# Graph attention on eight cores: the leaky line made in the take of the scores, and the sums turned by pairs of heads

### Which function is being tuned?

```python
h = jnp.maximum(_layernorm(x, axis=-1), 0.0)          # x: (8, 1024, 64), adj: (8, 1024, 1024), 0.8% ones
q, k, v = ((h @ W + b).reshape(b_, m, 8, 64) for W, b in ((Wq, bq), (Wk, bk), (Wv, bv)))
scores = jnp.einsum('bmhd,bnhd->bhmn', q, k) / 8.0
scores = scores + jnp.transpose(edge_bias[edges], (0, 3, 1, 2))
scores = jax.nn.leaky_relu(scores, 0.2)
scores = jnp.where(mask, scores, -1e9)                # mask = edges > 0
attn = jax.nn.softmax(scores, axis=-1)
out = jnp.einsum('bhmn,bnhd->bmhd', attn, v).reshape(b_, m, 512)
return x + out @ Wp + bp
```

### What does the change do?

The line. Before, y = max(s + shift, 5 s + bias) was made by GpSimd (line) and VectorE (bend). Now ScalarE makes relu of 4 times the biased score from the PSUM bank (lift), VectorE adds it to the score in the take and finds the row's extreme in the same instruction, and GpSimd subtracts the row's extreme in place. The bend and the shift arithmetic are gone, and the later stages lag one step less. The copies of the values and of the turned sums go from ScalarE to VectorE, and so does ScalarE's half of the 16-bit copies of the keys but for the first tile. The beta sums of the first half are made ahead of the loop.

The sums. Before, one 128x128 transpose turned the sums of a pair and left each group on its own half of the partitions, and the projection multiplied them by weights padded with zeros: 8 products with 128 columns moving. Now four matmuls with columns of the identity put even and odd heads on the two halves, and the projection is 2 x 4 products with 64 columns moving; the zeros aren't needed.

```diff
+LEAK = 0.2
-        KEYS_16, NATURAL, A_LINE, Y, TURN, PV, NORM, TURN_O, PROJECT = -3, 1, 2, 3, 4, 5, 6, 7, 8
+        KEYS_16, NATURAL, LINE, TURN, PV, NORM, TURN_O, PROJECT = -3, 1, 1, 3, 4, 5, 6, 7
             def line(p, u):
-                n, i = 2 * p + u, slot(p, u)
-                if n >= 4:
-                    pool.wait_ge(y_ready, n - 3)
-                pool.wait_ge(a_bias_ready, p // 2 + 1)
+                i = slot(p, u)
+                pool.wait_ge(scores_taken, 2 * p + u + 1)
                 pool.nop(nofuse=True)
-                nc.gpsimd.tensor_scalar(a_line[:, i % 4, :], w[:, i, :], 5.0, a_bias[:, i:i + 1], ALU.mult, ALU.add)\
-                    .then_inc(a_ready, 1)
+                nc.gpsimd.tensor_scalar(w[:, i, :], w[:, i, :], -1.0, top_neg[:, i:i + 1], ALU.mult, ALU.add)\
+                    .then_inc(y_ready, 1)
             def turn_o(p):
-                pe.transpose(turned_o, o_norm[:, p % 2].rearrange("p u d -> p (u d)"), ident[:, :]).then_inc(o_turned_done, 1)
+                for u in range(2):
+                    for a, rows in enumerate(both):
+                        last = pe.matmul(turned_o[rows, D * u:D * u + D], o_norm[:, p % 2, u, :],
+                                         ident[:, :].rearrange("p (c a q) -> p a c q", a=2, q=GQ)[:, a], start=True, stop=True)
+                last.then_inc(o_turned_done, 1)
             def project(n):
-                for h in range(H):
-                    last = pe.matmul(proj_bank, o_turned[:, n % 2, h].rearrange("p i q -> p (i q)"),
-                                     w_halves[:, h].rearrange("p u d -> p (u d)"), start=(h == 0), stop=(h == H - 1))
+                for u in range(2):
+                    for c in range(HP):
+                        last = pe.matmul(proj_bank[:, D * u:D * u + D], o_turned[:, n % 2, c, u].rearrange("p i q -> p (i q)"),
+                                         w_pairs[:, c], start=(c == 0), stop=(c == HP - 1))
+            def lift_scores(p, u):
+                if u == 0:
+                    if p % (PAIRS // 2) == 0:
+                        act.wait_ge(beta_ready, p // (PAIRS // 2) + 1)
+                    act.wait_ge(scores_ready, p + 1)
+                nc.scalar.activation(steep[:, p % 2, u, :], row_banks[p % 2][:, SLOTS * u:SLOTS * u + SLOTS], ACT.Relu,
+                                     bias=beta[:, p // PPT, u, p % PPT:p % PPT + 1], scale=1.0 / LEAK - 1.0)\
+                    .then_inc(scores_lifted, 1)
             def exp(p):
-                                     ACT.Exp, scale=0.8).then_inc(probs_ready, 1)
+                                     ACT.Exp).then_inc(probs_ready, 1)
             def take_scores(p, u):
-                    dve.wait_ge(scores_ready, p + 1)
-                nc.vector.tensor_scalar(w[:, i, :], row_banks[p % 2][:, SLOTS * u:SLOTS * u + SLOTS], 0.25, LEAST,
-                                        ALU.mult, ALU.max, accum_out=wmax[:, i:i + 1]).then_inc(scores_taken, 1)
+                    dve.wait_ge(scores_lifted, 2 * p + 2)
+                dve.nop(nofuse=True)
+                nc.vector.tensor_tensor_reduce(w[:, i, :], row_banks[p % 2][:, SLOTS * u:SLOTS * u + SLOTS], steep[:, p % 2, u, :],
+                                               -LEAK, -LEAST, ALU.add, ALU.min, top_neg[:, i:i + 1]).then_inc(scores_taken, 1)
-            def bend(p, u):
-                i = slot(p, u)
-                dve.wait_ge(a_ready, 2 * p + u + 1)
-                nc.vector.scalar_tensor_tensor(w[:, i, :], w[:, i, :], shift[:, i:i + 1], a_line[:, i % 4, :],
-                                               ALU.add, ALU.max).then_inc(y_ready, 1)
...
             def step(s):            # VectorE, after
+                p = pair(s, NORM)
+                if p is not None:
+                    invert(p)
+                    norm(p)
+                p = pair(s, TURN_O)
+                if p is not None:
+                    copy_o(p)
...                                 # mark, count_used, take_ranks as before
+                p = pair(s)
+                if p is not None:
+                    for u in range(2):
+                        take_scores(p, u)
+                p = pair(s, NATURAL)
+                if p is not None:
+                    copy_natural(p)
+                due = piece(s, KEYS_16)
+                if due is not None and due[1] % 2 == 0:
+                    copy_keys_16(*due)
```

More of the change, by code:

```diff
@@ L93, in preln_graph_attention @@
         pt = sb("pt", [P, 2, 2, 2, P], F32, fast)
-        a_line = sb("a_line", [P, 4, SLOTS], F32, fast)
         sel = sb("sel", [P, GPT, P], BF16, fast)
@@ L106, in preln_graph_attention @@
         o_norm = sb("o_norm", [P, 2, 2, D], F32, fast)
-        o_turned = sb("o_turned", [P, 2, H, 2 * PPT, GQ], F32, fast)
+        o_turned = sb("o_turned", [P, 2, HP, 2, 2 * PPT, GQ], F32, fast)
         beta_pick = sb("beta_pick", [P, M // 2 // GQ, GQ], F32, fast)
@@ L118, in preln_graph_attention @@
         mean_rep = sb("mean_rep", [P, P], F32, fast)
-        w_halves = sb("w_halves", [P, H, 2, D], F32, fast)
+        w_pairs = sb("w_pairs", [P, HP, D], F32, fast)
         w_sum = sb("w_sum", [P, D], F32, fast)
@@ L140, in preln_graph_attention @@
         joined = sb("joined", [P, BLOCKS, 2], F32, fast)
[L141 to L144, removed]
+        top_neg = sb("top_neg", [P, 2 * RING], F32, fast)
+        steep = sb("steep", [P, 2, 2, SLOTS], F32, fast)
         den_inv = sb("den_inv", [P, 2, 2], F32, fast)
@@ L207, in preln_graph_attention @@
             "heads_ready", "value_weights_ready", "w_sum_ready"))
-        heads_begun, halves_zero, halves_ready, warm_ready, q_full_ready = (sem(n) for n in (
-            "heads_begun", "halves_zero", "halves_ready", "warm_ready", "q_full_ready"))
-        t_16_copied = [sem(f"t_16_copied{i}") for i in range(2)]
+        heads_begun, pairs_ready, warm_ready, q_full_ready = (sem(n) for n in (
+            "heads_begun", "pairs_ready", "warm_ready", "q_full_ready"))
+        t_16_copied = [sem(f"t_16_copied{i}") for i in range(3)]
         values_in, fold_half, groups_begun, groups_ready = (sem(n) for n in (
             "values_in", "fold_half", "groups_begun", "groups_ready"))
-        q_split = sem("q_split")
+        q_split, same_q_ready = sem("q_split"), sem("same_q_ready")
         x_in = [sem(f"x_in{i}") for i in range(2)]
@@ L225, in preln_graph_attention @@
                                         "col_sums", "mean_ready", "vec_done", "vec_ready"))
-        (scores_ready, scores_taken, neg_ready, shift_ready, a_bias_ready, a_ready, y_ready, y_turned, probs_ready,
+        (scores_ready, scores_lifted, scores_taken, y_ready, y_turned, probs_ready,
          nat_done, nat_copied, pv_done, den_inv_ready, o_normed, o_turned_done, o_copied, proj_done, x_res_in, x_added,
          vec_added, summed, out_done, flag_steps, flag_turned, kinds_known) = (sem(n) for n in (
-            "scores_ready", "scores_taken", "neg_ready", "shift_ready", "a_bias_ready", "a_ready", "y_ready", "y_turned",
+            "scores_ready", "scores_lifted", "scores_taken", "y_ready", "y_turned",
             "probs_ready", "nat_done", "nat_copied", "pv_done", "den_inv_ready", "o_normed", "o_turned_done", "o_copied",
@@ L875, in _ @@
                                     pattern=[[-GQ, GPT]], channel_multiplier=-1).then_inc(groups_ready, 1)
-            nc.gpsimd.memset(w_halves[:, :, :, :], 0.0).then_inc(halves_zero, 1)
             nc.gpsimd.tensor_scalar(sel[:, :, :].rearrange("p g (h q) -> p g h q", q=GQ),
@@ L886, in _ @@
             load_adj(2)
-            pool.wait_ge(halves_zero, 1)
             pool.wait_ge(values_in, 16)
@@ L922, in step @@
             def step(s):
-                p = pair(s, A_LINE)
+                p = pair(s, LINE)
                 if p is not None:
@@ L1121, in natural @@
                 if p % PPT == 0:
-                    for i in range(2):
-                        pe.wait_ge(t_16_copied[i], 2 * (p // PPT) + 2)
+                    pe.wait_ge(t_16_copied[0], 2 * (p // PPT) + 2)
+                    pe.wait_ge(*((t_16_copied[2], 2 * (p // PPT)) if p else (t_16_copied[1], 2)))
                 if p >= 1:
@@ L1163, in turn_o @@
                 use("turn", o_copied, p + 1)
-                pe.transpose(turned_o, o_norm[:, p % 2].rearrange("p u d -> p (u d)"), ident[:, :]).then_inc(o_turned_done, 1)
+                for u in range(2):
[3 more added lines that the diff above has]
+                last.then_inc(o_turned_done, 1)
                 if p >= PAIRS - 2:
-                    keep_warm(2)
+                    keep_warm(2, turn_banks[1])
             def project(n):
@@ L1172, in project @@
                 if n == 0:
-                    pe.wait_ge(halves_ready, 2)
+                    pe.wait_ge(pairs_ready, 2)
                 use("turn", summed, 2 * n + 2)
-                for h in range(H):
-                    last = pe.matmul(proj_bank, o_turned[:, n % 2, h].rearrange("p i q -> p (i q)"),
```

(96 more changed lines are left out.)

### What did one profiled run look like?

The page is one execution under the profiler, slowest core; times in us unless marked ns, Lnnn a source line. Parts: engine busy times, 40 slices in busy tenths (PEclk is TensorE's granted clock), DMA queues, the critical chain, the costliest instruction groups (busy, mean ns, idle before and its releaser), DMA issues.

```text
span 135.6 us, 4604 instructions; the slowest of 8 cores (134.0 to 135.6 us)
## 1 busy us (share of the span) xinstructions
PE 123.0 (91%) x1626; PEld 102.0 (75%) x1626; DVE 112.6 (83%) x453; ACT 96.3 (71%) x238; POOL 91.5 (67%) x159
## 2 busy tenths in 40 slices
PE   6999886999895999998999999998989999999950
PEld 2356755788784998987888989887978999998550
DVE  2788896989999998988989878989889799977510
ACT  3267889787974679698986696989928899536400
POOL 6951009988889778898888889888984835542000
PEclk9999999999999599999999999999999999999999
DMA  4699954719309000450018000000000000000001
GB/s 99 84 137 146 193 86 40 197 19 135 160 5 154 1 5 2 65 94 0 5 11 149 19 5 5 0 5 0 7 11 9 7 0 0 5 5 22 0 10 31
DMA packets 3231, 6.53 MB, mean 48 GB/s; under 512 B 1282, under 2 KB 1538, under 8 KB 3202
## 3 DMA queue, kind: packets, MB, share of 16 engines
q0 software_dynamic: 1296, 4.19, 21.4%
q1 hardware_dynamic: 1906, 1.97, 5.3%
HBM read 9.57 MB, written 0.79 MB: 76 GB/s over the span
## 4 chain that ended last, share of the span: by engine, by line
PE 39%; DVE 26%; POOL 14%; issue 10%; ACT 4%; DMA 2%; SPq 0%; DVEq 0%; POOLq 0%
POOL a_line L897 8%; PE bank L1157 8%; PE bank L1139 6%; DVE w L1524 4%; DVE w L1553 4%; PE bank L1164 4%; DVE onehot L1488 4%; PE bank L1113 3%; PE bank L1115 3%; PE bank L1116 3%; PE bank L1176 3%; PE bank L1050 3%; DMA x_rows<-x_by_tile 2%; POOL q_hi L918 2%; POOL t L905 2%
## 5 line engine op out<-in xcount | busy, mean ns | idle before, releaser
L897 POOL TENSOR_SCALAR a_line<-w,a_bias 128x256 f32<-128x256 f32 x64 | 36.5, 570 | 15.0 <-DVE a_bias L1638 8.7
L1553 DVE SCALAR_TENSOR_TENSOR w<-w,shift,a_line 128x256 f32<-128x256 f32 x64 | 33.4, 526 | 1.7 <-POOL a_line L897 1.6
L1524 DVE TENSOR_SCALAR_CACHE_REDUCE w<-bank 128x256 f32<-128x256 f32 x64 | 24.4, 417 | 4.0 <-PE bank L1116 3.8
L1115 PE MATMUL bank<-t_sb,q_hi 128*128 128x256 f32 x64 | 23.6, 371 | 0.0
L1311 ACT ACTIVATE t_sb<-bank 128x512 fp32r<-128x512 f32 x32 | 19.1, 608 | 5.7 <-PE bank L1129 4.4
L1157 PE MATMUL bank<-nat_sb,pt 128*64 128x65 f32 x512 | 22.2, 229 | 0.9 <-DVE o_norm L1546 0.9
L1348 ACT ACTIVATE pt<-bank 128x512 f32<-128x512 f32 x32 | 19.1, 597 | 5.4 <-PE bank L1139 5.2
L920 POOL TENSOR_TENSOR q_lo<-q_full,q_hi 128x256 fp32r<-128x256 f32 x24 | 19.2, 802 | 2.0
L1139 PE MATMUL bank<-ident,w 128*128 128x128 f32 x128 | 20.1, 280 | 0.4 <-ACT pt L1348 0.4
L1157 PEld LDWEIGHTS bank<-nat_sb,pt 128*64 128x64 f32 x512 | 17.9, 139 | 3.1 <-ACT pt L1348 0.9
L1116 PE MATMUL bank<-t_sb,q_lo 128*128 128x256 f32 x64 | 18.1, 283 | 0.0
(11 more groups left out here) (143 smaller groups left out, 256.1 us busy)
## 6 DMA issues: line engine op xcount, KB each, us to landing
adj_bf<-adj_both POOLq DMA_DIRECT2D x7, 512.0 KB, 6.3
adj_bf<-adj_both POOLq DMA_DIRECT2D x2, 256.0 KB, 8.4
stack_store<-h_stack SPq DMA_DIRECT2D x1, 512.0 KB, 6.3
wts<-weights SPq DMA_DIRECT2D x1, 386.0 KB, 8.8
wts<-weights SPq DMA_DIRECT2D x1, 260.0 KB, 4.2
x_rows<-x_by_tile SPq DMA_DIRECT2D x2, 128.0 KB, 2.7
x_res<-x_by_half SPq DMA_DIRECT2D x1, 256.0 KB, 4.8
out<-out_sb SPq DMA_DIRECT2D x8, 32.0 KB
```

The costliest lines, as they stand in the source:

```text
L897: nc.gpsimd.tensor_scalar(a_line[:, i % 4, :], w[:, i, :], 5.0, a_bias[:, i:i + 1], ALU.mult, ALU.add)\
L1115: pe.matmul(dst, q_hi[:, y % 2, GPT * (t % 2) + g, :], keys, start=False, stop=False)
L1524: nc.vector.tensor_scalar(w[:, i, :], row_banks[p % 2][:, SLOTS * u:SLOTS * u + SLOTS], 0.25, LEAST, ALU.mult, ALU.max, accum_out=wmax[:, ...
L1553: nc.vector.scalar_tensor_tensor(w[:, i, :], w[:, i, :], shift[:, i:i + 1], a_line[:, i % 4, :], ALU.add, ALU.max).then_inc(y_ready, 1)
```

### How long did it take before?

| | before |
|---|---|
| median time | 138.08 us |
| the profiled execution | 137.36 us, span of its slowest core 135.6 us |
| busy share | TensorE 91%, VectorE 83%, ScalarE 71%, GpSimd 67% |
| chain that ended last | PE 39%, DVE 26%, POOL 14%, issue 10% |
| copy of the turned sums, ScalarE (L1381) | 281 ns x32 |
| 128x512 copies of the keys to 16 bits | ScalarE 630 ns x16, GpSimd 731 ns x16 |

### What was predicted before the run?

The prediction took TensorE to bound the kernel where the change acts. From 138.1 us it took 0.7 us net for turn and projection and 1.8 us for stalls, giving 135.6 us, range 132.8 to 138.8.

### What happened to the run time?

Run time went up by 7.0%.

The kernel after takes 147.53 us (median of 4 runs, 146.83 to 149.97), the kernel before 137.92 us (median of 4, 136.47 to 138.24). The ratio is 1.070, 95% interval 1.060 to 1.081. The prediction was 135.6 us. In some executions the cores of one die show a lower granted clock and the time is some per cent longer, as in the 149.97 us; this ratio leaves such runs out.

A forecast was written before the change was run, and what follows sets the result against it.

The forecast's parts named there:

- Both stay under TensorE's step: ScalarE and VectorE, after swapping copies, bends and lifts, each stay below TensorE's step of about 2.9 us a pair.
- The gain from the stalls: Ahead of the line, a take without waiting for a second pair and a shorter pipeline save 1.8 us, at most 4.
- The projection of half the columns: On TensorE, 16 passes fall from 1.87 us to an estimated 1.2 us; four projections save 2.7 us.
- The turn: On TensorE, a 0.26 us transpose becomes eight passes of 0.31 us plus the start: +0.06 us a pair, +2 us.
- The take: On VectorE, the fused take should cost near the old 0.417 us.
- the strongest way to the other side: Scores pass ScalarE then VectorE; a 0.6 us take makes norms late, about 0.1 us a pair: 139.5 us; slower 0.17.

### Why was the prediction wrong?

The forecast was 135.6 us, faster; the kernel went from 137.92 to 147.53 us.

**The main cause.** The lift, the relu that ScalarE now makes of each pair's scores ahead of VectorE's take, is the largest single cost. The median core of the eight took 134.7 us before and 140.0 us with the line changed alone; with the lifts left out of that kernel it took 131.85 us. So the lifts cost 8.15 us, and the rest of the line's edit gained 2.85 us. With two activations of the same size on ScalarE, for which the take did not wait, it took 135.4 us: 3.55 us are their load, 4.6 us their place in series. (Both of these kernels leave out the nonlinear part of the leaky line.) Among cores of equal granted clock (0.986 to 0.991) over all executions the lifts cost 7.8 us and the wait 4.5 us of them, so it is not the clock. The sums turned by head pairs add 2.15 us more on the median core (140.0 to 142.15), and 3.05 us of the 10.5 us between the two slowest cores are those by which the slowest core, at a lower granted clock, moved away from the median.

**"Both stay under TensorE's step" was true and did not help.** The prediction weighed ScalarE and VectorE by their busy time in a pair, and both stayed below TensorE (66% and 69% of the span after, TensorE 90%). The step that failed is the conclusion that a step placed on an engine below TensorE's pace costs nothing: the lift has no term in the forecast's sum. On core 0 of the kernel after, the first lift of a pair starts 0.78 us behind the last matmul of its scores, as late as the take did before (0.81 us). Then the two lifts run for 0.84 us, and the take starts 0.17 us behind them, so it starts at 1.80 us. All 24 stretches in which VectorE idled ahead of a pair's first take there, 18.7 us in all, ended within 0.2 us of the end of the second lift. ScalarE also serves the lift in a fixed order, behind key copies, mask copies and small steps. In the chain of the kernel after on core 0, one such stretch reads (start us, us, what):

```profile
63.25 0.73 ACT q_full L1347 x2
...
64.81 0.29 ACT alone L1368
...
65.16 0.59 issue
65.75 0.24 ACT steep L1326
65.98 0.73 issue
66.72 0.22 DVE w L1513
...
67.49 0.34 DVE nat_sb L1529
67.83 0.33 DVE t L1521
...
68.55 0.28 DVE o_turned L1537
68.83 0.54 DVE onehot L1476
...
69.50 0.22 DVE cnt_unused L1458
...
69.87 1.97 PE bank L1175 x16
```

and the timeline there:

```profile
65.75 0.84 ACT L1326 ACTIVATE steep<-bank,beta 128x256 f32<-128x256 f32 x2
...
66.72 0.42 DVE L1513 CUSTOM_DVE_ANT_0 w<-bank,steep 128x256 f32<-128x256 f32 x1 [0.73 <-issue]
```

The views call the 0.73 us ahead of the take "issue", time for which they name no cause; the second lift, for which the take waits, ends at 66.59 us within it. The late lift delays the take, the take delays all that VectorE has behind it in its own fixed order, and TensorE, which needs the PSUM bank that the turned sums share with the slot counts, starts its projection (L1175) last of all. VectorE's idle time ahead of the take rose from 4.0 to 20.2 us on the slowest core. ScalarE and VectorE do read the same PSUM bank here, one after the other. The Trainium skill, "PSUM — Partial Sum Buffer", section "PSUM bank collisions raise a hardware error", says that two engines must not touch one bank and quadrant at once, two reads included; no run here shows a collision, but by that rule lift and take can't overlap on the same scores.

**The gain from the stalls is not refuted.** The prediction took 1.8 us for the shorter way of the line and the shorter pipeline. Without the lifts the rest of the line's edit gained 2.85 us, and the lifts took that back almost three times over. But the kernel without lifts does less work on ScalarE than either whole kernel (75.3 us busy against 96.3 before), so how much of the 2.85 us comes from the stalls is not shown.

**The projection of half the columns was mis-sized.** The prediction let 16 passes fall from 1.87 us to 1.2 us and counted 2.7 us for four projections. With half the columns moving in the kernel before they took 1.81 us, where the same ones took 1.87 us, and that kernel, which leaves out half of the outputs, measured 1.001 of its time (0.995 to 1.007). A pass with 128 stationary columns took 0.12 us with 128 columns moving and 0.11 us with 64. The Trainium skill, "TensorE: Matmul & The Clock Gate", section "LDWEIGHTS (loading the stationary operand)", puts the cost of a load by the stationary operand's columns alone, an estimate of 128 / 1.2 = 107 ns; the trace's 0.11 to 0.12 us a pass lie near it.

**The turn was mis-sized too.** The prediction put the single transpose at the 0.26 us of the chain, eight passes at 0.31 us from the pace of the weighing, and took 0.06 us a pair. From its start to the start of the next matmul, the single transpose held TensorE 5.1 us over 32 pairs on core 0, 0.16 us each, and the eight passes hold it 11.7 us, 0.36 us each: 0.2 us a pair. The larger part of the error is the 0.26 us: the chain counts to an end that is modelled, and the next matmul starts before it. The four-part turn put alone into the kernel before, with the projection as it was, measured 1.034 (1.021 to 1.047), the whole new sums 1.040 (1.029 to 1.052). So the turn is the sums' cost. The median core even took 138.8 us with the turn alone and 137.0 us with the whole new sums; what gives that back was not tested.

**The take was sized right** (421 ns, forecast 417), and so the strongest way to the other side was named for the wrong reason. It had the scores passing ScalarE and then VectorE and the norm coming late, but only if the take slowed to 0.6 us, and priced it at 139.5 us. (Its own 0.1 us a pair over 32 pairs is 3.2 us, which on 135.6 us gives 138.8.) The take did not slow, and scores that come late behind ScalarE came anyway.

**What the prediction had no term for is the clock.** The time is that of the slowest core. After, that core was 3.95 us above the median of the eight, before 0.9 us. On the slowest core of after the granted clock fell to 0.50, the 1.2 GHz level, twice inside the loop, near 42 and near 72 us. Stretches around the second fall (us, busy time and count by engine, then the granted clock, DMA share, GB/s):

```profile
70.00:72.00 2.00, 0.92 (x17) 0.77 (x15) 1.90 (x10) 1.17 (x3) 1.92 (x4) 1.00 1.01 199
72.00:74.00 2.00, 2.00 (x13) 2.00 (x13) 0.57 (x3) 0.00 (x0) 1.18 (x3) 0.61 0.05 10
74.00:76.00 2.00, 2.00 (x21) 1.76 (x21) 0.65 (x3) 0.00 (x0) 0.00 (x0) 0.50 0.00 0
```

The projection in that core's timeline (start us, us, then the idle time before it and what ended it):

```profile
71.69 2.96 PE L1175 MATMUL bank<-w_pairs,o_turned 128*128 128x64 f32 x16 [0.55 <-DVE cnt_sums L1458]
```

TensorE is busy for 0.92 of 2 us while it waits for VectorE ahead of the projection, and then the granted clock falls to 0.50, and the projection takes 2.96 us instead of 1.97 on core 0. On core 0 waits of the same size left the clock at 1.00:

```profile
68.00:70.00 2.00, 0.93 (x18) 0.76 (x15) 1.90 (x11) 1.36 (x4) 1.92 (x4) 1.00 1.02 205
```

The Trainium skill, "TensorE: Matmul & The Clock Gate", section "What's actually happening", says that the gate follows how busy the array has been of late. The fall on the slowest core agrees, and core 0 shows that on equal programs it catches some cores and not others.

The falls go with the waits across the kernels that were run. In each profiled execution, look for a fall between 70 and 76 us. The kernel before, half the projection's columns, the four-part turn, the new sums, the line without lifts and the line with a lift beside had none on any of their 48 cores. The kernel after and the line alone had one on 2 of 8 cores each, where TensorE's emptiest 2 us, between 67 and 73 us, held 0.92 us of work on every core. With the copy of the sums on ScalarE it was 4 of 8 cores (0.85 us), with that and the projection at its old lag 6 of 8 (0.84 us). With the projection at its old lag alone it was all 8 (0.47 us):

```profile
68.00:70.00 2.00, 0.47 (x11) 0.36 (x10) 1.90 (x7) 1.28 (x4) 1.92 (x4) 1.00 1.07 217
70.00:72.00 2.00, 2.00 (x29) 1.86 (x29) 1.90 (x11) 0.00 (x0) 0.92 (x3) 0.65 0.01 0
```

So taking away the take's wait for the lift took this fall away too. The kernel with a lift beside still had 2 us with about 0.98 us of work, and no fall. What decides which core is caught stays open.

Falls at other places stand in all sorts of kernels, as near 44 us on the slowest core before. That bears on what else stays open: the kernels with the copy of the sums back on ScalarE have median cores (139.75 and 140.6 us) like the line alone's (140.0 us), but had a slowest core of over 144 us in their profiled executions. Those two cores (clocks 0.960 and 0.972) had, beside the fall near 75 us, an early one near 13 us. Nothing was run to tell what drew that one down.

### What carries over to other kernels?

An engine that is idle a third of the time can still be the wrong place for a step that stands in the middle of a chain: ask how long it runs, what stands ahead of it in that engine's fixed order, and what the engine behind it holds back meanwhile. Count a matmul by its passes and by its stationary columns before counting on fewer moving ones, and take what it costs from its start to the start of the next one. On several cores, waits on TensorE can have a second price, since a fall of the clock on one core can set the time.

### What did the runs show of the hardware that was not expected?

- Two fp32 forms of the projection, 16 passes each with 128 stationary columns, take 1.87 us with 128 columns moving and 1.81 us with 64 at the same place of core 0's chain.
- The reduction of two operands with a row extreme, one from PSUM and one from SBUF, takes 421 ns for 128x256, the plain one on one operand 417 ns.
- An fp32 transpose of 128x128 in a row of matmuls held TensorE 0.16 us, the same data in four fp32 matmuls of 64 stationary and 64 moving columns (eight passes) some 0.38 us (12.2 us over 32 pairs).
- The kernel after on its eight cores had granted clocks from 0.958 to 0.990 in one execution, and spans from 141.1 to 146.1 us with them.
- In five kernels TensorE's granted clock fell between 70 and 76 us on 2, 2, 4, 6 and 8 of 8 cores. In the emptiest 2 us just before, TensorE had worked 0.92, 0.92, 0.85, 0.84 and 0.47 us. In six others it fell there on none of 48 cores.
